# A routed feed-forward layer gated at its hidden rows, a ring of three groups of fetched rows, and an unrolled attention stage

## The diff under test

The gates, 0.25 times the probability of each chosen expert and zero for the others, are written as eight more columns behind each normalised row of XN, so that a row of tokens is 136 wide instead of 128. The rows are stored once these columns are there (gates_kept), not chunk by chunk as they are normalised. DVE builds a mask of the expert of each tile (tile_mask), takes each slot's gate out of the fetched row, and applies it where silu and psU are multiplied into hr. gate_results on ACT and the multiplications by gates at the end go; POOL adds Y as soon as it is loaded. The ring of fetched rows has three groups instead of two and lies where the transposed tokens of the shared expert lay, so the fetch waits until all but the last eight steps of that expert have read them; a slot of the ring comes free with xT_done instead of xT_psum. The attention stage and its loads are emitted without a loop (`straight=True`).

```diff
...
 GROUPS = TILES_R // GT
+ROW = D + E
+RING = 3
 BATCH = 4
...
               ("invert", 6), ("scale_q", 6), ("weigh_v", 5), ("attend", 6), ("add_attention", 9)]
-ACT_STAGES = [("tanh_g", 8), ("gate_results", 0), ("denominator", 6), ("copy_yT", 7), ("copy_anT", 4),
+ACT_STAGES = [("tanh_g", 8), ("denominator", 6), ("copy_yT", 7), ("copy_anT", 4),
               ("weights", 5), ("squares", 4)]
...
-        tokens = nc.dram_tensor("tokens", [NT, D], fp32, kind="Internal").ap()
+        tokens = nc.dram_tensor("tokens", [NT, ROW], fp32, kind="Internal").ap()
...
         pos_part = sb("pos_part", [P, 2, TOPK * TILES])
-        gates = sb("gates", [P, TOPK, TILES])
+        gate_terms = sb("gate_terms", [P, GT, E])
+        slot_gates = sb("slot_gates", [P, 2, GT])
         found = sb("found", [P, TILES_R])
...
             [(name, [P, TILES, E], fp32) for name in ("logit", "prob", "cand", "onehot0", "onehot1")] +
-            [(name, [P, E, TILES], fp32) for name in ("tot", "cum", "excl", "pick", "need")] +
-            [("tile_cmp", [P, TILES_R, E], fp32)])
+            [(name, [P, E, TILES], fp32) for name in ("tot", "cum", "excl", "pick", "need")])
         xTH = memory["xTH"]
...
         need = memory["need"]
-        tile_cmp = memory["tile_cmp"]
         memory = overlaid(
-            [("rows", [P, 2, GT, D], fp32),
-             ("hr", [P, 2, F], fp32),
+            [("hr", [P, 2, F], fp32),
              ("hT", [P, 2, FT, P], fp32),
              ("yout", [P, 2, GT, D], fp32)],
-            [("XN", [P, TILES, D], fp32)])
-        rows = memory["rows"]
+            [("XN", [P, TILES, ROW], fp32)])
         hr = memory["hr"]
...
             [("YF", [P, TOPK, TILES, D], fp32)],
+            [("rows", [P, RING, GT, ROW], fp32), ("tile_mask", [P, TILES_R, E], fp32),
+             ("tile_cmp", [P, TILES_R, E], fp32)],
             [("XNT", [P, NT], fp32)],
...
         XNT = memory["XNT"]
+        rows = memory["rows"]
+        tile_mask = memory["tile_mask"]
+        tile_cmp = memory["tile_cmp"]
         YF = memory["YF"]
...
         sh_added = sem("sh_added")
-        rows_in = [sem(f"rows_in{p}") for p in range(2)]
+        rows_in = [sem(f"rows_in{p}") for p in range(RING)]
         xT_psum = sem("xT_psum")
...
         yf_in = [sem(f"yf_in{c}") for c in range(CHUNKS)]
-        y_scaled = sem("y_scaled")
+        gate_link = sem("gate_link")
+        gate_done = sem("gate_done")
+        gates_kept = sem("gates_kept")
         add_link = sem("add_link")
...
             for l in range(2):
-                def keep_tokens(s):
-                    sp.wait_ge(xn_done, s.i + (l * CHUNKS + 1))
-                    chunk = bass.ds(s.i * CH, CH)
+                sp.wait_ge(gates_kept, l + 1)
+                for c in range(CHUNKS):
+                    chunk = slice(c * CH, (c + 1) * CH)
                     sp.dma_start(tokens_v[:, chunk, :], XN[:, chunk, :]).then_inc(tokens_out, 16)
-
-                pipelined(sp, [(keep_tokens, 0)], CHUNKS, 2)
...
                     for k in range(TOPK):
-                        sp.dma_start(Y[:, s.u, k, :, :], results_v[:, k, bass.ds(s.i * TB, TB), :])\
-                          .then_inc(y_in[s.u], 16)
-
-                pipelined(sp, [(load_results, 0)], BATCHES, 4)
+                        sp.dma_start(Y[:, s.u % 4, k, :, :], results_v[:, k, bass.ds(s.i * TB, TB), :])\
+                          .then_inc(y_in[s.u % 4], 16)
+
+                pipelined(sp, [(load_results, 0)], BATCHES, 4, straight=True)
...
                 xs = X[:, bass.ds(s.i * TB, TB), :]
-                wait_apart(pool, y_scaled, s.i + 1)
+                pool.wait_ge(y_in[s.i % 4], 16 * TOPK * (s.i // 4 + 1))
                 if s.first == 0:
...
                 pool.wait_ge(table_done, l + 1)
+                pool.wait_ge(u_full, first_shared[l] + SHARED - 2 * FT)
-                    if s.past(2):
-                        pool.wait_ge(xT_psum, s.i + (l * GROUPS - 1))
+                    if s.past(RING):
+                        pool.wait_ge(xT_done, s.i + (l * GROUPS - RING + 1))
                     for t in range(GT):
                         pool.indirect_dma_start(
-                            rows[:, s.u, t, :], None, tokens,
+                            rows[:, s.i % RING, t, :], None, tokens,
                             bass.IndirectOffsetOnAxis(ap=source[:, tile:tile + 1], axis=0))\
-                            .then_inc(rows_in[s.u], 16)
+                            .then_inc(rows_in[s.i % RING], 16)
...
-                    pipelined(pool, [(stages[n], d) for n, d in POOL_STAGES], BATCHES, 4,
+                    pipelined(pool, [(stages[n], d) for n, d in POOL_STAGES], BATCHES, 4, straight=True,
                               at={k: scale_ahead(chunks) for k, chunks in LN_STEPS.items() if k < POOL_END})
...
                 ys, xs = YF[:, :, chunk, :], X[:, chunk, :]
-                link.then(pool.tensor_tensor(ys, ys, gates[:, :, chunk].unsqueeze(3).to_broadcast([P, TOPK, CH, D]),
-                                             ALU.mult))
                 link.then(pool.tensor_tensor(xs, xs, ys[:, 0, :, :], ALU.add))
...
                 for t in range(CH):
-                    i = dve.tensor_scalar(XN[:, s.i * CH + t, :], X[:, s.i * CH + t, :],
+                    i = dve.tensor_scalar(XN[:, s.i * CH + t, 0:D], X[:, s.i * CH + t, :],
                                           ln_mv[:, s.u % 2, t, 0:1], ln_rstd[:, s.u % 2, t:t + 1],
...
                    .then_inc(picked, 1)
+                route.then(dve.scalar_tensor_tensor(cand[:, :, :], onehot[0][:, :, :], 0.25, wide(top[0][:, :], TE),
+                                                    ALU.mult, ALU.mult))
+                route.then(dve.scalar_tensor_tensor(prob[:, :, :], onehot[1][:, :, :], 0.25, wide(top[1][:, :], TE),
+                                                    ALU.mult, ALU.mult))
+                dve.tensor_tensor(XN[:, :, D:ROW], cand[:, :, :], prob[:, :, :], ALU.add).then_inc(gates_kept, 1)
                 shared_steps(2)
...
-                    for k in range(TOPK):
-                        dve.tensor_scalar(gates[:, k, :], top[k][:, :], 0.25, None, ALU.mult)
-
                     cmp3 = [P, TILES_R, E]
                     route.then(dve.tensor_reduce(tile_e[:, :], tile_cmp[:, :, :], X_AXIS, ALU.add))
+                    route.then(dve.tensor_tensor(tile_mask[:, :, :], wide(tile_no[:, :], cmp3),
+                                                 tstart[:, :].unsqueeze(1).to_broadcast(cmp3), ALU.is_ge))
+                    route.then(dve.tensor_tensor(tile_mask[:, :, :], tile_mask[:, :, :], tile_cmp[:, :, :],
+                                                 ALU.subtract))
                     dve.tensor_scalar(w_off[:, :], tile_e[:, :], float(E - 1), float(F),
...
-                    gated(hr[:, s.u % 2, :], s, first_routed[l])
+                    t, par = s.i % GT, s.i // GT % 2
+                    dve.wait_ge(silu_done, s.i + (first_routed[l] + 1))
+                    dve.wait_ge(u_full, s.i + (first_routed[l] + 1))
+                    if t == 0:
+                        dve.wait_ge(gate_done, GROUPS * l + s.i // GT + 1)
+                    dve.scalar_tensor_tensor(hr[:, s.u % 2, :], silu[:, s.u % 2, :], slot_gates[:, par, t:t + 1],
+                                             psU[:, s.u % 2, :], ALU.mult, ALU.mult).then_inc(h_done, 1)
...
                     dve.tensor_copy(xTH[:, par, :, :].rearrange(flat), psT[:, :]).then_inc(xT_link, 1)
+                    dve.tensor_tensor(gate_terms[:, :, :], rows[:, g % RING, :, D:ROW],
+                                      tile_mask[:, g * GT:(g + 1) * GT, :], ALU.mult).then_inc(gate_link, 1)
                     dve.wait_ge(xT_link, g + (GROUPS * l + 1))
                        .then_inc(xT_done, 1)
+                    dve.wait_ge(gate_link, g + (GROUPS * l + 1))
+                    dve.tensor_reduce(slot_gates[:, par, :], gate_terms[:, :, :], X_AXIS, ALU.add)\
+                       .then_inc(gate_done, 1)
...
-                pipelined(dve, [(stages[n], d) for n, d in DVE_STAGES], BATCHES, 2,
+                pipelined(dve, [(stages[n], d) for n, d in DVE_STAGES], BATCHES, 2, straight=True,
                           at={k: ln_ahead(chunks) for k, chunks in LN_STEPS.items()})
...
                 for k in range(TOPK):
-                    for t in range(c * CH, (c + 1) * CH):
-                        i = dve.scalar_tensor_tensor(X[:, t, :], YF[:, k, t, :], gates[:, k, t:t + 1], X[:, t, :],
-                                                     ALU.mult, ALU.add)
+                    xs = X[:, c * CH:(c + 1) * CH, :]
+                    i = dve.tensor_tensor(xs, xs, YF[:, k, c * CH:(c + 1) * CH, :], ALU.add)
                     if k == 0:
...
-                def gate_results(s):
-
-                    act.wait_ge(y_in[s.u % 4], 16 * TOPK * (s.over(4) + 1))
-                    for k in range(TOPK):
-                        for t in range(TB):
```

(16 more changed lines are left out.)

## The computation

```python
x = x + 0.5 * ffn(layernorm(x))
x = x + attn(layernorm(x))
x = x + 0.5 * ffn(layernorm(x))

def attn(x):          # q, k, v, y: 128 wide
    q, k, v = split(rms_norm(x) @ w_qkv.T); q = rms_norm(q); k = rms_norm(k)
    w = exp(k); kv = cumsum(w * v); w = cumsum(w)
    y = sigmoid(q) * kv / (w + 1e-6)
    u, g = split(y @ w_swiglu.T)
    return x + (u * silu(g)) @ w_out.T

def ffn(x):           # 8 experts, hidden width 512, 2 chosen for each token
    probs = softmax(x @ gate_W.T); top_v, top_i = top_k(probs, 2)
    routed = sum over the 2 experts e of top_v[e] * ((silu(x @ w1_e) * (x @ w3_e)) @ w2_e)
    shared = mean over 8 of (silu(x @ w1_s) * (x @ w3_s)) @ w2_s
    return 0.5 * shared + 0.5 * routed
```

## Where the time went without the edit

| | |
|---|---|
| time, median of 3 runs (lowest to highest) | 809.25 us (808.6 to 810.39) |
| profiled execution, its own time | 807.06 us |
| profiled execution, span | 805.3 us |
| mean granted TensorE clock | 0.953 |
| PE busy | 689.7 us (86%) |
| DVE busy | 458.8 us (57%) |
| ACT busy | 347.6 us (43%) |
| POOL busy | 438.9 us (54%) |
| DMA moved | 44.02 MB |

### Profiler output for the unedited kernel

One profiled execution on the slowest core, in us unless ns is written; L12 is line 12 of the kernel. 1 busy time (PEld: TensorE's weight loads), 2 busy tenths in 40 slices (PEclk: granted clock), 3 DMA queues, 4 the chain that ended last, 5 costly groups with the idle time before them and its releaser, 6 DMA issues. The chain is left out here.

```text
span 805.3 us, 13176 instructions
## 1 busy us (share of the span) xinstructions
PE 689.7 (86%) x4308; PEld 587.8 (73%) x4308; DVE 458.8 (57%) x1108; ACT 347.6 (43%) x889; POOL 438.9 (54%) x508
## 2 busy tenths in 40 slices
PE   3878999999999999557877699899999999999930
PEld 3756778888888888525655487678888888888830
DVE  6598674434444444259999828765444344444428
ACT  2612652444444444377764362562344444444410
POOL 5793006567666674379886250003366667666343
PEclk9989999999999999869989989999999999999975
DMA  9700001111111111221101010000111111112047
GB/s 309 275 1 1 1 4 45 40 47 50 46 46 48 49 47 33 65 80 51 43 13 36 24 34 1 1 2 27 27 44 47 46 51 46 46 46 48 27 123 215
DMA packets 45149, 44.02 MB, mean 55 GB/s; under 512 B 6048, under 2 KB 39840, under 8 KB 44704
## 3 DMA queue, kind: packets, MB, share of 16 engines
q1 hardware_dynamic: 31648, 22.22, 8.7%
q0 software_dynamic: 9216, 18.89, 8.5%
q10 hardware_dynamic: 4224, 2.10, 0.9%
HBM read 27.46 MB, written 15.73 MB: 54 GB/s over the span
## 5 line engine op out<-in xcount | busy, mean ns | idle before, releaser
L577 POOL DMA_INDIRECT rows<-tokens,source x144 | 138.0, 958 | 176.5 <-DVE source L858 119.0
L594 POOL DMA_INDIRECT results<-yout,target x144 | 140.8, 978 | 107.8 <-DVE yout L911 73.9
L706 DVE TENSOR_TENSOR hr<-silu,psU 128x512 f32<-128x512 f32 x144 | 99.1, 688 | 173.9 <-PE psU L1198 172.6
L1109 ACT ACTIVATE silu<-psG 128x512 f32<-128x512 f32 x144 | 86.3, 599 | 165.6 <-PE psG L1198 165.4
L1347 PE MATMUL psY<-W,hT 128*128 x1120 | 147.9, 275 | 0.0
L1347 PEld LDWEIGHTS psY<-W,hT 128*128 128x128 f32 x1120 | 136.1, 192 | 0.0
L1102 ACT ACTIVATE hT<-psH 128x512 f32<-128x512 f32 x144 | 86.0, 597 | 77.0 <-PE psH L1330 77.0
L1330 PE MATMUL psH<-ident,hr 128*128 128x128 f32 x576 | 86.2, 272 | 0.0
L1330 PEld LDWEIGHTS psH<-ident,hr 128*128 128x128 f32 x576 | 71.6, 140 | 18.9
L706 DVE TENSOR_TENSOR hs<-silu,psU 128x512 f32<-128x512 f32 x64 | 43.7, 686 | 49.8 <-ACT silu L1061 23.4
L1196 PE MATMUL psG<-W13H,xTH 128*128 x144 | 68.5, 476 | 0.0
(11 more groups left out here) (175 smaller groups left out, 1278.9 us busy)
## 6 DMA issues: line engine op xcount, KB each, us to landing
W<-w_e SPq DMA_DIRECT2D x3, 2048.0 KB, 13.3
tokens<-XN SPq DMA_DIRECT2D x16, 256.0 KB, 3.1
Y<-results SPq DMA_DIRECT2D x32, 128.0 KB, 2.2
YF<-results SPq DMA_DIRECT2D x16, 256.0 KB, 4.8
rows<-tokens,source POOLq DMA_INDIRECT x144, 2.5
results<-yout,target POOLq DMA_INDIRECT x144, 2.2
X<-x SPq DMA_DIRECT2D x8, 256.0 KB, 5.6
out<-X ACTq DMA_DIRECT2D x8, 256.0 KB, 2.4
```

The lines of the kernel that those rows point to most:

```text
L577: pool.indirect_dma_start(rows[:, s.u, t, :], None, tokens, bass.IndirectOffsetOnAxis(ap=source[:, tile:tile + 1], axis=0))\
L594: pool.indirect_dma_start(results, bass.IndirectOffsetOnAxis(ap=target[:, tile:tile + 1], axis=0), yout[:, s.u, t, :], None).then_inc(y_se ...
L706: dve.tensor_tensor(hidden, silu[:, s.u % 2, :], psU[:, s.u % 2, :], ALU.mult).then_inc(h_done, 1)
L1109: act.activation(silu[:, s.u % 2, :], psG[:, s.u % 2, :], ACT.Silu).then_inc(silu_done, 1)
```

## A guess before measuring

It took PE to bound the routed stretches and DVE the attention and the end, where DMA traffic would bound next. 809.25 - 5.5 (end) - 2 (attention) + 2 (routing) = 803.75 us; predicted 803.7, range 798.5 to 808.5.

## On the chip

Faster: a run takes 0.69% less time than it did.

| | before | after |
|---|---|---|
| median over ten executions (lowest to highest) | 808.16 us (805.72 to 810.39) | 802.64 us (800.54 to 804.0) |
| ratio, 95% interval | | 0.9931 (0.9916 to 0.9946) |
| profiled execution, span | 805.3 us | 800.0 us |
| DVE, ACT, POOL busy | 458.8, 347.6, 438.9 us | 467.0, 329.7, 434.5 us |

The kernel is 5.5 us faster, 0.7%. Cut at the same operations, the two traces show where the 5.3 us of the spans come from. Each row is the length of a stretch, read from the start times of its first and last operation.

What follows compares the result with a forecast made beforehand.

Steps and rivals of the forecast that it cites:

- the tail: End of the kernel: stores wait for DVE's small pieces; with fewer additions DMA traffic bounds it, minus 5.5 us.
- the attention: Attention stretch: DVE is near full, ACT's dropped work is off its path except before the first sequence; minus 2 us.
- the routing: Before each routed stretch: new DVE operations take about 2.5 us a layer, half counted; plus 2 us for both layers.
- the routed tiles: Routed stretches: PE is always busy and DVE has room, so gates and deeper ring neither cost nor save anything.
- The strongest way to a slower time: Routing chain, late row store and waiting fetch start both routed stretches some 5 us later, about 812 us; slower: chance 0.10.

## Afterwards

### Why the prediction was right, and which of its terms were not

The forecast was 803.7 us, the time is 802.64; the forecast gain, counted from 809.25 us, was 5.5 us, and so is the measured one, counted from 808.16. The direction was right by its reasons. That the size fits so well is luck: of the terms one was close (the tail), one half of what was measured (the attention), one right for neither layer (the routing, 3.0 and 0 us for twice 1), and one was put at nothing (the routed tiles), and the errors cancelled. The main cause of the gain is work with the gates that ended on a critical path in two places: in the tail on DVE (4.7 us by the trace; with it put back the kernel took 807.75 us) and in the attention on ACT (with it put back 807.4 us). Either one alone, put back, undoes the whole gain of 5.5 us (ratios to the kernel before of 1.0016 and 1.0012), because 3.0 us lost in the first layer and 1.8 us in the routed tiles stand against the two.

**The tail: minus 5.5 us forecast, minus 4.7 measured.** The step was that DVE, with 19.5 us of small pieces, held the last stores back, and that the DMA engines would set the end once it did not. So it was: DVE now needs 9.4 us instead of 19.5, and its waits end with the loads; with the small pieces put back the tail took 28.4 us instead of 23.3. The size was a little off because the stores that were left did not move at the 345 GB/s that the forecast took: traffic was 333 GB/s from 794 to 796 us, but 167 and then 131 GB/s in the last 4 us, where the last store could start only at 797.3 us, behind the last additions, and landed 2.3 us later. (The forecast's own end, 799.5 us instead of 805.3, is a gain of 5.8 us, of which it counted 5.5.)

**The attention: minus 2 us forecast, minus 3.9 measured.** The forecast took DVE, busy 29.0 of 30 us, for the bound, and concluded that ACT's work, 23.7 of 30 us, was off the path except before the first sequence (that part, 1.1 us, was right). This is the step that failed. ACT works in a fixed order, and the four multiplications of a step, 1.29 us, stood ahead of the copy (den) for which DVE's reciprocal waits; they delayed it by about 0.3 us, the rest of them filled a wait of ACT. DVE's waits of 0.1 us at two places in each step hardly show in its busy share, and yet a step took about 5.70 us instead of 5.33 to 5.49. With ACT's work put back the stretch grew from 122.2 to 127.3 us, and with loops instead of straight code to 123.8. The two do not add up to the 3.9 us: straight code with ACT's work (127.3) is slower than loops with it (126.1). All of this 1.3 us arises before DVE's first ha, 33.6 us after the first load instead of 32.3; from there to the sixteenth ha both take 91.5 us. So while ACT's work stands in the way, straight code gains nothing in the steps. Why the start differs stays open.

**The routing: plus 1 us forecast for each layer, plus 3.0 and 0 measured.** The forecast read the price of the new operations and the slack from a stretch in layer 3 and applied it to both layers. In layer 3 there was enough slack: DVE waited 2.60 us for PE at the place where these operations now stand, and now waits 1.36. In layer 1 the three operations of 128x256 run while POOL splits the expert weights, and take 2.6, 1.1 and 2.4 us instead of 0.42 each. Of this delay of 6.2 us 2.7 came back, since two later operations of the chain (excl and cnt), 1.08 and 2.19 us before, now ran after POOL was done, in 0.43 and 0.17 us. With the three operations moved behind the splitting the first routed product started at 129.8 us instead of 132.6, which shows the cause. The strongest way to a slower time named the late store and fetch of the rows; neither cost anything in layer 1, since with the columns made at 99 us the routed tiles began as early as before the change, and in layer 3 nothing was lost either.

**The routed tiles: 0 forecast, plus 0.9 us in each of the two layers measured.** PE never waits there, in either kernel, and yet each tile takes 12 ns longer. It is not the gated multiplication, 747 ns on DVE instead of 688: with the plain one the stretch stayed at 204.4 us. With two unused tiles that put xTH, xTL, hr, hT and yout, through which a routed tile's data pass, back to their former addresses, it was 203.5 us as before the change. So the place of tiles in SBUF sets these 1.8 us. Which of the tiles it is was not tried: xTH and xTL had moved by 96 bytes a partition, hr, hT and yout by 6496, and the unused tiles also shifted silu and the fetched rows, by 96 bytes to places that are not their former ones. What the two kernels with 203.5 us share is that all seven begin at a multiple of 128 bytes, where in the changed kernel they begin 32 bytes behind one; that this is the reason is not shown.

**Not in the sum: minus 1.0 us in the shared expert of layer 3.** This stretch starts at 464 us, and the granted clock was at its lower level, 1.2 GHz, until about 470 us before and 467 us after, behind attention steps in which PE had gaps (one of 2.3 us ends at 462.7 us in the kernel before). In all eight traces the stretch is the longer, the longer this lasts in it: 104.1 us with 3.0 us at the lower clock, 104.2 with 3.7, 104.7 with 4.7, 105.4 with 6.3. It varies from 104.1 to 105.4 us among kernels with the same code there, so this part is no effect of the change that can be relied on.

### What to carry to other kernels

Work on an engine that is not the busiest can still cost time in every step, if it stands in that engine's order ahead of what the busiest one waits for: look at what lies ahead of the operation that the busiest engine waits for, not at busy shares. Before operations are added to a chain on DVE, read what GpSimd does at that time; an operation with two SBUF inputs lasted there until the GpSimd operation beside it was done, up to 0.3 us longer, whatever its own size: 2.60 us instead of 0.42 for 128x256, and 2.19 instead of 0.17 for 128x8. When a stretch in which the engine never waits changes its length, compare the durations of single operations, and then the addresses.

### What the runs showed of the hardware that was not expected

The time of PE's products depends on where tiles lie in SBUF. The product of W13L with xTH took 387 to 396 ns in the kernel before and with the former addresses of xTH, xTL, hr, hT and yout restored, and 394 to 405 ns in the changed kernel, over 144 tiles each; the six products of a tile together took 12 ns more, 0.45% of the tile's 2.83 us, for the same instructions. The Trainium skill, "SBUF — State Buffer", section "SBUF: two separate sides", says that within the engine side only the port pair shared by DVE and GpSimd causes contention, and that PE never waits on anyone. These runs differ from that by 12 ns a tile, if what they show is contention; what mechanism it is stays open.
